# Masked rows folded on GpSimd before VectorE sums them, with four reorderings

### What does this kernel compute?

```python
def bi_wkv(r, k, v, w, u, time_emb):        # k = v = the side input
    tf = sigmoid(sum(time_emb, -1))
    decay = exp(-exp(w)) * (0.5 + 0.5 * tf)
    ek = exp(minimum(k, 30)); ekv = ek * v
    nf, df = forward scan over tokens of a = a * decay + ekv, b = b * decay + ek
    nb, db = the same, backward
    euk = exp(minimum(u + k, 30))
    num = nf + nb - ekv + euk * v
    den = df + db - ek + euk
    return sigmoid(r) * num / maximum(den, 1e-8) * (0.8 + 0.2 * tf)

gate, up = split(bi_wkv(x, side, ...) @ W_gate_up.T)      # 2 x 1408 inner
y = (silu(gate) * up) @ W_down.T
x = x + y / sqrt(mean(y * y, -1) + 1e-6)

h = layernorm(bi_wkv(x, side, ...)) * gamma + beta        # xf in the kernel
best tile of 64 per token: argmax of sign(h) against slope signatures, cluster first
x_slice = the 8 channels of h that belong to that tile
mn, mx = min and max of x_slice over all tokens of that tile
u = clip((x_slice - mn) / (mx - mn + 1e-8), 0, 1 - 1e-6)
x = x + bi_wkv(x, side, ...) + scatter((base[tile, j, knot] + slope[tile, j, knot] * frac(16 u)) * scale[tile])
```

### Which lines change?

Five things change. GpSimd folds the masked rows of batches 0 to 2 twice, 512 columns to 256 and to 128, right after its weighing at pair 3; VectorE then sums 128 columns per row instead of 512, at pair 5 instead of pair 4 (the last batch's sums stay). In batches 0 to 2 the squares and the root of y for rows 1 to 3 are issued at the end of the row before. GpSimd's product ekv is issued ahead of the unpacking of weights in batch 0. In the end the ranges are turned after the fifth look-up and looked up after the sixth, the last two look-ups behind them. A semaphore, slice_folded, is new.

```diff
--- before.py
+++ after.py
@@ -26,7 +26,7 @@
 
 UNPACK = (2, 2, 1, 1, 1, 1, 1, 1, 1, 1, 0)
 
-GATHER_AT = 4
+GATHER_AT = 5
 
 IN_DRAM = (0, 1, 2, 3, 4, 5, 6, 7, 12, 13)
 CHUNKS = ((0, 2), (2, 4), (4, 8), (8, 12), (12, 16))
@@ -487,15 +487,20 @@
             low_product(3)
             low_product(4)
 
+            def y_root(t):
+
+                c = t % TC
+                g.wait_ge(s["y_mean_square"], t + 1)
+                g.tensor_tensor(stat[:, RS, c:c + 1], stat[:, SSQEPS, c:c + 1], half[:, :], ALU.pow).then_inc(s["y_root"], 1)
+
             def rows(t, first=True, second=True, cap=None, weigh=None):
 
                 c, c1 = t % TC, (t - 1) % TC
                 if second:
                     g.wait_ge(s["variance_ready"], t)
                     g.tensor_tensor(stat[:, RSTD, c1:c1 + 1], stat[:, VAREPS, c1:c1 + 1], half[:, :], ALU.pow).then_inc(s["variance_root"], 1)
-                if first:
-                    g.wait_ge(s["y_mean_square"], t + 1)
-                    g.tensor_tensor(stat[:, RS, c:c + 1], stat[:, SSQEPS, c:c + 1], half[:, :], ALU.pow).then_inc(s["y_root"], 1)
+                if first and (c == 0 or t >= NCH - TC):
+                    y_root(t)
                 if cap is not None:
                     exponentials(shares[cap])
                 if second and t < NCH:
@@ -503,6 +508,8 @@
                     g.tensor_tensor(xf[:, c1, :], xf[:, c1, :], gam[:, :], ALU.mult).then_inc(s["gamma_applied"], 1)
                 if weigh is not None:
                     seeded(weigh)
+                if first and c + 1 < TC and t < NCH - TC:
+                    y_root(t + 1)
                 if first:
                     g.wait_ge(s["mixed_ready"], t + 1)
                     g.tensor_tensor(z[:, t, :], z[:, t, :], xf[:, c, :], ALU.add).then_inc(s["residual_added"], 1)
@@ -515,14 +522,25 @@
                 g.tensor_tensor(rows, rows, onehot[:, TC * b + lo:TC * b + hi, :].rearrange("p c t -> p (c t)").unsqueeze(2)
                                 .broadcast_to([P, (hi - lo) * TILES, SLICE]), ALU.mult).then_inc(s["slice_selected"], 1)
 
+            def fold_slice(b):
+
+                for n in range(2):
+                    w = C >> n + 1
+                    g.wait_ge(*((s["slice_selected"], b + 1) if n == 0 else (s["slice_folded"], 2 * b + 1)))
+                    g.tensor_tensor(xf[:, :, 0:w], xf[:, :, 0:w], xf[:, :, w:2 * w], ALU.add).then_inc(s["slice_folded"], 1)
+
             def mix(b, i):
                 _, weigh, _, cap = mixing(b, i)
-                if cap is not None and i < PAIRS:
-                    exponentials(shares[cap])
                 if weigh is not None:
                     seeded(weigh)
 
+            def mix_first(b, i):
+                cap = mixing(b, i)[3]
+                if cap is not None:
+                    exponentials(shares[cap])
+
             def iteration(b, last):
+                mix_first(b, -1)
                 mix(b, -1)
                 for j in range(PAIRS):
                     e = PAIRS * b + j
@@ -532,10 +550,13 @@
                     g.tensor_tensor(h_lo[:, j, :], Tg[:, j % 2, :], h_hi[:, j, :], ALU.subtract).then_inc(s["hidden_low"], 1)
                     if b > 0 and j == 0:
                         rows(TC * b, first=False)
+                    mix_first(b, j)
                     if b == 0:
                         for i in unpack_with(j):
                             low_product(i)
                     mix(b, j)
+                    if b > 0 and j == SELECT_AT:
+                        fold_slice(b - 1)
                 for c in range(TC):
                     rows(TC * b + c, second=c > 0, cap=mixing(b, PAIRS + c)[3], weigh=mixing(b, PAIRS + c)[1])
 
@@ -676,16 +697,21 @@
                     a.wait_ge(s["signs_turned"], t)
                 a.activation(sgn[:, :], xf[:, t % TC, :], ACT.Sign).then_inc(s["signs_ready"], 1)
 
+            def y_squares(t):
+
+                c = t % TC
+                a.wait_ge(s["y_ready"], t + 1)
+                a.activation(junk[:, :], y_bank(c), ACT.Square, accum_out=stat[:, SSQ, c:c + 1]).then_inc(s["y_squares_summed"], 1)
+                a.wait_ge(s["y_squares_summed"], t + 1)
+                a.activation(stat[:, SSQEPS, c:c + 1], stat[:, SSQ, c:c + 1], ACT.Copy, scale=1.0 / C, bias=1e-6 / 64.0).then_inc(s["y_mean_square"], 1)
+
             def rows(t, first=True, second=True, third=True, mixes=(None, None, None, None)):
 
                 c, c1 = t % TC, (t - 1) % TC
                 if second:
                     deviations(t - 1)
-                if first:
-                    a.wait_ge(s["y_ready"], t + 1)
-                    a.activation(junk[:, :], y_bank(c), ACT.Square, accum_out=stat[:, SSQ, c:c + 1]).then_inc(s["y_squares_summed"], 1)
-                    a.wait_ge(s["y_squares_summed"], t + 1)
-                    a.activation(stat[:, SSQEPS, c:c + 1], stat[:, SSQ, c:c + 1], ACT.Copy, scale=1.0 / C, bias=1e-6 / 64.0).then_inc(s["y_mean_square"], 1)
+                if first and (c == 0 or t >= NCH - TC):
+                    y_squares(t)
                 if first and c == 0:
                     q1_row(t)
                 if third and t != NCH - 1:
@@ -711,6 +737,8 @@
                         squares(mixes[2])
                     a.wait_ge(s["mixed_ready"], t + 1)
                     a.activation(stat[:, NMEAN, c:c + 1], stat[:, SUM, c:c + 1], ACT.Copy, scale=-1.0 / C).then_inc(s["mean_ready"], 1)
+                    if c + 1 < TC and t < NCH - TC:
+                        y_squares(t + 1)
                 if first and c + 1 < TC:
                     q1_row(t + 1)
 
@@ -956,15 +984,18 @@
             pe.wait_ge(s["chosen_copied"], B - 1)
             look_up(range(4))
             turn_chosen(B - 1)
-            look_up(range(4, 8))
+            look_up(range(4, 5))
             pe.wait_ge(s["ranges_updated"], B)
             for i in range(2):
                 nc.tensor.transpose(ps[0:TILES, 3, P * i:P * (i + 1)], run[:, i, :], ident[:, :]).then_inc(s["ranges_turned"], 1)
+            look_up(range(5, 6))
             pe.wait_ge(s["ranges_in_parts"], 3)
+            pe.wait_ge(s["chosen_copied"], B)
             for c in range(NCH):
                 last = nc.tensor.matmul(ps[:, Y0 + 1, 12 * c:12 * (c + 1)], ohT[:, c * P:(c + 1) * P],
                                         look_part[:, :, :].rearrange("p a b -> p (a b)"), start=True, stop=True)
             last.then_inc(s["range_looked_up"], 1)
+            look_up(range(6, 8))
 
 
         @block.vector
@@ -1213,8 +1244,12 @@
 
             def gather(b, lo=0, hi=TC):
 
-                v.wait_ge(s["slice_selected"], b + 1 if lo == 0 else b + 2)
-                nc.vector.tensor_reduce(xs[:, TC * b + lo:TC * b + hi, :], xf[:, lo:hi, :].rearrange("p c (t j) -> p c j t", j=SLICE),
+                if b < B - 1:
+                    v.wait_ge(s["slice_folded"], 2 * b + 2)
+                else:
+                    v.wait_ge(s["slice_selected"], b + 1 if lo == 0 else b + 2)
+                left = C // 4 if b < B - 1 else C
+                nc.vector.tensor_reduce(xs[:, TC * b + lo:TC * b + hi, :], xf[:, lo:hi, 0:left].rearrange("p c (t j) -> p c j t", j=SLICE),
                                         axis=AX, op=ALU.add).then_inc(s["slice_ready"], 1)
 
             def ranges(b):
```

More of the change, by code:

```diff
@@ L199, in build_program @@
                  "decay_scale_ready rate_exp_ready mixing_scales_ready scales_raised "
-                 "code_placed sign_carried value_masked slopes_summed slope_signs_ready "
+                 "code_placed sign_carried value_masked slice_folded slopes_summed slope_signs_ready "
                  "slope_diagonal_ready kin_ready marks_made marks_copied ranks_ready ranges_started "
```

### What did one profiled run look like?

One profiled execution on the slowest core, in us unless ns is written; L12 is line 12 of the kernel. 1 busy time (PEld: TensorE's weight loads), 2 busy tenths in 40 slices (PEclk: granted clock), 3 DMA queues, 4 the chain that ended last, 5 costly groups with the idle time before them and its releaser, 6 DMA issues.

```text
span 598.8 us, 6133 instructions
## 1 busy us (share of the span) xinstructions
PE 404.4 (68%) x1878; PEld 185.5 (31%) x1878; DVE 494.5 (83%) x712; ACT 326.9 (55%) x628; POOL 359.2 (60%) x299
## 2 busy tenths in 40 slices
PE   0000157787747689979496899794969988996800
PEld 0000013233314234424252444342424443543500
DVE  2989847899998948999987689999867799586597
ACT  2643703555446877535566774456677634457405
POOL 2484684977765674766566567457574754546046
PEclk9999998889879899989887999897979999998555
DMA  7500010000024010001000110001000100220004
GB/s 250 199 18 18 1 70 19 18 18 18 19 87 159 19 63 25 19 18 37 18 31 5 70 35 20 19 18 37 18 1 1 36 0 0 88 95 0 1 1 107
DMA packets 14513, 25.06 MB, mean 42 GB/s; under 512 B 3152, under 2 KB 3344, under 8 KB 14480
## 3 DMA queue, kind: packets, MB, share of 16 engines
q1 hardware_dynamic: 13040, 24.62, 11.8%
q0 software_dynamic: 1440, 0.04, 0.7%
HBM read 20.42 MB, written 4.24 MB: 41 GB/s over the span
## 4 chain that ended last, share of the span: by engine, by line
DVE 44%; PE 20%; issue 18%; ACT 6%; POOL 5%; POOLq 0%; DVEq 0%; ACTq 0%
DVE F L1036 11%; DVE G L1043 7%; DVE F L1052 3%; PE ps L940 3%; PE ps L941 3%; PE ps L942 3%; DVE G L1068 3%; DVE ps L1060 3%; PE ps L835 2%; DVE Tg L1272 2%; DVE Tg L1268 2%; PE ps L837 2%; PE ps L836 2%; DVE xs L1217 2%; PE ps L885 2%
## 5 line engine op out<-in xcount | busy, mean ns | idle before, releaser
L835 PE MATMUL ps<-base_hi,wg_hi 128*128 128x512 f16 x352 | 139.0, 395 | 66.2 <-DVE Tg L1268 29.1
L836 PE MATMUL ps<-base_lo,wg_hi 128*128 128x512 f16 x352 | 138.7, 394 | 0.0
L837 PE MATMUL ps<-base_hi,wg_lo 128*128 128x512 f16 x352 | 138.5, 393 | 0.0
L532 POOL TENSOR_TENSOR h_lo<-Tg,h_hi 128x512 f16<-128x512 f32 x44 | 51.8, 1177 | 97.2 <-ACT h_hi L788 97.1
L940 PE MATMUL ps<-wd_hi,h_hi 128*128 128x512 f16 x176 | 70.8, 402 | 42.6 <-DVE xf L1192 17.8
L788 ACT ACTIVATE h_hi<-Tg 128x512 f16<-128x512 f32 x44 | 27.7, 629 | 107.9 <-DVE Tg L1272 107.9
L1043 DVE TENSOR_TENSOR_SCAN G<-ps,F 128x512 f32<-128x512 f32 x64 | 78.9, 1275 | 1.1
L419 POOL TENSOR_TENSOR ekv<-E,vs 128x512 f32<-128x512 f32 x32 | 40.7, 1271 | 55.2 <-ACT E L582 34.3
L835 PEld LDWEIGHTS ps<-base_hi,wg_hi 128*128 128x128 f16 x352 | 35.3, 100 | 116.1 <-issue 33.1
L941 PE MATMUL ps<-wd_lo,h_hi 128*128 128x512 bf16 x176 | 70.3, 400 | 0.0
L942 PE MATMUL ps<-wd_hi,h_lo 128*128 128x512 f16 x176 | 69.9, 397 | 0.0
(11 more groups left out here) (169 smaller groups left out, 892.1 us busy)
## 6 DMA issues: line engine op xcount, KB each, us to landing
kbuf<-in_kT SPq DMA_DIRECT2D x32, 256.0 KB, 3.1
xTb<-in_xT SPq DMA_DIRECT2D x4, 1024.0 KB, 5.1
z<-in_x SPq DMA_DIRECT2D x4, 1024.0 KB, 9.8
out<-z SPq DMA_DIRECT2D x16, 256.0 KB, 2.6
h_lo<-in_gu_pack SPq DMA_DIRECT2D x1, 704.0 KB, 6.7
xf<-in_gu_scale SPq DMA_DIRECT2D x1, 704.0 KB, 8.0
z<-in_dn_pack SPq DMA_DIRECT2D x1, 640.0 KB, 11.6
h_hi<-in_dn_scale SPq DMA_DIRECT2D x1, 640.0 KB, 12.2
```

Source lines behind the costliest of these rows:

```text
L532: g.tensor_tensor(h_lo[:, j, :], Tg[:, j % 2, :], h_hi[:, j, :], ALU.subtract).then_inc(s["hidden_low"], 1)
L835: nc.tensor.matmul(dst, wg_hi[:, m, cols], base_hi[:, m, :], start=(m == 0), stop=False)
L836: nc.tensor.matmul(dst, wg_hi[:, m, cols], base_lo[:, m, :], start=False, stop=False)
L837: return nc.tensor.matmul(dst, wg_lo[:, m, cols], base_hi[:, m, :], start=False, stop=(m == CT - 1))
```

### What were the times without the change?

| what | value |
|---|---|
| median time | 599.83 us |
| profiled execution, its time / span | 600.59 us / 598.8 us |
| VectorE (DVE) busy | 494.5 us, 83% |
| TensorE (PE) busy | 404.4 us, 68% |
| GpSimd (POOL) busy | 359.2 us, 60% |
| ScalarE (ACT) busy | 326.9 us, 55% |
| mean granted TensorE clock | 0.907 |
| chain that ended last | DVE 44%, PE 20%, issue 18%, ACT 6%, POOL 5% |
| VectorE idle before L1183 (x + y / rms), put down to GpSimd's root of y (L498) | 27.1 us over 16 rows |
| VectorE idle before L1036 (scan of ekv), put down to GpSimd's product (L419) | 3.1 us over 32 scans |

### Faster or slower?

Change in run time: -0.74%.

The changed kernel takes 595.51 us, the median of eight runs (593.41 to 598.11), against 599.82 us (599.46 to 600.53): a ratio of 0.9926, with a 95% interval of 0.9905 to 0.9948. It is 4.3 us faster; 9.3 had been forecast. Its runs also spread over 4.7 us where those of before spread over 1.1. The profiled execution is the fastest of the eight.

A forecast was written before the change was run, and what follows sets the result against it. VectorE was taken to set the pace where the pairs run. From 599.8 us, 5.4 (sums), 3.8 (end) and 0.5 (exponentials first) came off, about 590; predicted 590.5 us, range 586 to 596.

The forecast's parts named there:

- The root of y a row ahead is worth little; both at zero: Rows of batches 0 to 2: early root put at zero, as VectorE's 27.1 us idle lies mostly where TensorE is late.
- That ScalarE might stall: On ScalarE, at early squares whose row of y isn't ready: named as possible, put at zero.
- GpSimd's product ekv ahead of the unpacking in batch 0: Batch 0, exponentials first: at most part of VectorE's 3.1 us of waits for ekv, taken as 0.5 us saved.
- The folded sum: Pairs, three batches: sum shrinks from 3.9 to 1.0 us; less waits of 0.4 and 0.7, saves 1.8 each, 5.4 us.
- the wait of 0.7 us for the fold: VectorE reaches the new sum near 375.5, GpSimd's folds end near 376.2; about 0.7 us waited per batch.
- The end, 3.8 us: After the last batch: ranges turned near 562.4 instead of 566.26, their look-up near 564.6 instead of 568.43; 3.8 us of chain.

### Why the forecast had the direction and not the size

The forecast was 590.5 us, 9.3 us faster; the kernel came out 4.3 us faster, at 595.51. The main cause is one part of the change that had been put at nothing: the squares and the root of y one row ahead. With these put back and all else kept, the kernel took 588.78 us, 11.3 us less than the kernel before, so they cost about 7 us; alone on the kernel before they made it 8.2 us slower (608.30 us). That the time still lies in the range of 586 to 596 is partly luck: another part of the change brought 2.7 us more than forecast and hid some of this cost.

- **"The root of y a row ahead is worth little; both at zero": the step that failed.** It was argued from VectorE, which idles 27.1 us for the root in the kernel before, and which did get its roots earlier: in row 2 of batch 1 it adds y to x 6.8 us after row 1's mixing instead of 8.5, and that idle time fell to 16.8 us in all. But the passage to the next batch does not end in that sum. Its products on TensorE wait for ScalarE's copy of the last turned row into xf, which in program order now stands behind the early squares. That copy's own start, and the turning of the signs on TensorE ahead of the products, come after the second mixing of row 2. This mixing waits for a tanh that stands on ScalarE behind the normalising of row 1, which waits for GpSimd's root of the variance, now behind the early root of y: it starts 0.5 us later and takes 0.99 us instead of 0.54. TensorE starts each next batch 1.5 us later, three times, 4.5 us. With the copy put ahead of the squares a passage lost 0.7 us, with GpSimd's root put back 0.8, with both undone nothing: two orders on two engines, and neither alone. These two kernels took 591.67 and 591.71 us.
- **What is left of the 7 us, 2.2 to 2.5, fits falls of TensorE's clock, and is shown in part.** In the profiled execution the first two passages lost 1.5 us and the third 3.2, after pauses of 1.69 and 1.84 us around the turning of the signs; there the products slow from 0.22 to 0.43 us apart, a granted clock of 0.66 over five microseconds, between full (2.4 GHz) and half (1.2 GHz). Where the early squares and root were the only change, the trace has two such falls and loses 7.9 us at the three passages, of 8.2 measured. The profiled execution of the changed kernel, the fastest of eight, has one. That the slower ones have more of them, and so the spread of 4.7 us, fits the spread of 0.8 with squares and root put back, but no slower execution of this kernel was profiled. The mean granted clocks do not settle it: the two slowest executions have the lowest, 0.903, and the fastest the highest, 0.911, but those of the kernel before go from 0.896 to 0.912 while their times stay within 1 us.
- **That ScalarE might stall was named, and the wrong thing was looked for.** The forecast feared squares whose y is not there yet. The early squares never waited for y; they held up what came behind them.
- **GpSimd's product ekv ahead of the unpacking in batch 0, "0.5": too small.** Alone it brought 3.2 us (596.90 us). The forecast allowed only part of VectorE's 3.1 us of waits for ekv. Those waits fell to 1.6 us; and it left out that GpSimd's unpacking slows VectorE's scaling of the high weights beside it (2.50 us against 0.69), a cost that stands in busy time and in no wait. The scalings took 13.1 us in all instead of 15.8.
- **The folded sum, 1.8 us per batch, 5.4 in all: near, in part by luck.** Alone it brought 4.7 us (595.46 us). The short sum took 1.07 us as forecast, and the scan did wait 0.36 us for ekv. The two folds took 3.76 us, not 2.8: the forecast had taken the rate of GpSimd's masking product (3.68 us for 2,048 columns), while GpSimd's sums of 512 columns take 1.26 us each. Still the wait of 0.7 us for the fold did not come; in its place VectorE's cap of the side input took 1.76 us instead of 0.42 beside the fold in batches 1 and 2, for a gain of 1.0 each. In batch 3, where the cap took 0.51 us, the gain was 2.5.
- **The end, 3.8 us: right.** The lookup of the ranges gained 3.8 us beyond what the ranges themselves had gained, and all of it reached the last instruction. No run has this part alone; in the traces all four kernels with the new order gain 3.8 us there.

The parts timed alone, -3.2, -4.7 and +8.2, with -3.8 for the end from the trace, add up to -3.5 against -4.3 measured; without the root, -11.7 against -11.3. So the parts add up to within a microsecond.

Executions differ in batch 0: profiled ones with ekv ahead of the unpacking lead by 4.3 to 5.9 us at its end. The traces show where. The products of batch 0's first pair start 0.43 us apart (1.2 GHz) and go over to 0.22 us (2.4 GHz) at 85.9 us in the changed kernel and in the one with the fold alone, at 87.9 in the kernel before, and at 88.5 to 88.7 in those with the early root alone, with ekv first alone and with squares and root put back; VectorE waits for them. Between profiled executions alike in this, ekv first is worth 4.8 us (5.9 against 1.1) and 4.6 (4.6 against 0.0). Why the timed gain of that part is only 3.2 stays open.

### What carries over to other kernels?

An instruction issued early on an engine in program order delays everything behind it there; before moving it, list what follows it on that engine and ask which engine ends the stage waiting for one of those, here TensorE for a copy on ScalarE. A wait of 27 us that another engine hides is not a budget to spend: here it fell by 10 us while the change lost 7 by it. The delay can also lengthen a pause behind which TensorE's clock falls. And waits alone do not show what a reordering can give: two engines that slow each other show it as longer busy time.

### What did the runs show of the hardware that was not expected?

VectorE's instructions took several times as long beside some of GpSimd's. The cap of 512 fp32 columns took 0.42 us in the median of 32, and 1.76 and 1.77 us when GpSimd's fold ran; the scaling of 1,024 fp16 columns took 0.69 us with GpSimd idle and 2.50 us beside its unpacking. The fold itself was not slowed: it took 3.76 to 3.77 us in all three batches, also in the one where the cap took 0.51, and at 1.26 us for 512 columns its 1,536 columns come to 3.8. The Trainium skill, page "SBUF — State Buffer", section "Who interferes with whom", says that the two share a pair of ports as an exclusive lock, so that the one that comes later stands still for the whole instruction, and that VectorE's tensor_scalar in a two-port mode and its operations with two inputs in SBUF are touched. The traces agree: the cap (a tensor_scalar) that started at 370.25, 0.87 us after the fold, ended at 372.01; the first of the two folds, which took 2.36 us in batches 1 and 3, would end at 371.7, an estimate.

TensorE's clock fell from full to half (2.4 to 1.2 GHz) at five of the 24 passages of the eight profiled kernels. All five had a pause of 1.69 to 2.70 us ahead of the turning of the signs; at the other 19 it was 1.52 us at most. The pause between the turning and the products does not tell them apart: behind 1.84 us the clock fell four times and stayed five times, and it fell once behind 1.02. The pause ahead of the turning is 0.7 us longer with GpSimd's early root; for the rest it follows the clock of the products of y just before, of which none to 14 ran at the lower level, and the 2.70 us stand where none did. So in these traces the early root adds to a pause whose length varies between executions. No run changed that pause alone, so that it decides is not shown. A fall cost 1.4 to 1.7 us each time.
